# A mixture-of-experts layer on eight cores: the x1 rows are added when an expert block begins

## The chip, the cores and the metric

The program runs on all 8 cores of one Trainium2 chip, each core on its own 2048 tokens. The metric is the device time of the slowest core in microseconds (us), as a median over runs. Engines are named as in the profile: PE is TensorE's matrix product and PEld its weight load, DVE is VectorE, ACT is ScalarE, POOL is GpSimd, SP is SyncE.

## What is computed

The reference is one layer: windowed attention with a residual and a layer norm, then a mixture of 8 experts (the best 2 for each token) with a residual and a second layer norm. The input is x of [2, 8192, 1024].

```python
x = _layernorm(x + attention(x, w_qkv))            # called x1 below
gate_probs = softmax(x @ Wg + bg)
topk_probs, topk_idx = top_k(gate_probs, 2)
topk_probs = topk_probs / sum(topk_probs)          # the two weights of a token sum to 1
h = gelu(x @ W1[e] + b1[e])                        # 1024 -> 4096, for each expert e
y = h @ W2[e] + b2[e]                              # 4096 -> 1024
x = _layernorm(x + weighted sum of the token's two y)
```

## The kernel before

**First part (to about 410 us).** Attention by windows of 128 tokens; its results are normalized to x1, written as bf16 rows to a DRAM table `x1rows` [2048, 1024], and turned into gate logits. DVE then ranks the tokens by expert and makes tables: `xid` (which x1 row stands in which place of which block), `wid` (which expert's weights block b needs) and so on.

**Expert part.** The 4096 pairs of token and expert are laid out in NBLK = 39 blocks of 128 rows, ordered by expert. The 4096 hidden columns are cut into NSL = 8 slices. The weights of slice s lie in `slot[s]`, 128x8192 bf16 (slot 0 has 1024 columns more, the bias b2). A unit (b, s) is one block with one slice: 32 matmuls of the first product (`first_product`, L612), gelu on ACT (L716), 8 matmuls of the second product (`second_product`, L623) into one of two pairs of PSUM banks `ps_y`, and two additions on DVE (`add`, L978), which gather the block's result in `y_acc` (f32, RY = 6 buffers). For slice 0 `add` takes the bias b2 from slot 0 in place of the accumulator. When the eighth slice is added, SP stores the block to a DRAM table `yrows` (L332, 512 KB).

The order of the 312 units is written out in `UNITS`: blocks overlap, so that a slice's weights are used by block b and five units later the next slice by the same block. Every engine walks the same list. At unit n:

- PE does `prep` for the blocks whose PREP_AT is n (eight transposes of the gathered rows `xg`, L600), then the first product of unit n, then the second product of unit n-1.
- DVE does `prep` (a copy of the transposes to `xb`, L956, and the bias b1), then `add(n - 1)`, and in the last stage `combine` and `deviation`.
- POOL issues `rows(b)` where ROWS_AT[b] is n (an indirect DMA of 128 x1 rows of bf16 into `xg`, two buffers, L409; it waits until the block two before is transposed), then the last stage's moves, then waits for the unit's second product and issues the indirect load of the same slice for block b+1 (L471). Where the expert stays the same, its index is out of bounds and nothing is moved. All these DMAs are in one POOL queue.

**Last stage.** From unit 208 on (about 1175 us) finished blocks are turned into output rows between the units, 16 tiles of 128 tokens in an order in which both rows of a token are already stored (`stok`, `spos`, `sgw`: token, the two places, the two weights). At G_AT[j] POOL issues three gathers (`last_rows`, L434, L437, L440): the tile's x1 rows (bf16, 256 KB), and its two rows of `yrows` (f32, 512 KB each). Ahead of them it waits for the store of block 23+j. At C_AT[j] DVE does `combine(j)`: two operations of 1024 columns, ya = ya * w0 + x1 (L1068) and yb = yb * w1 + ya (L1072), one unit later `deviation(j)` (L1079 to L1101, mean and variance and a root by steps); ACT scales (`finish`, L723), and POOL scatters the rows to the output (L450). The tiles 0 to 12 use the buffers `tya`, `tyb`, `tx1` (two each), the last three lie in weight slots that are no longer needed (named w in the profile). The last three tiles' G_AT are 307, 310 and 314, around the last unit, 311.

Of the kernel before, what the change touches and what calls it, by code (L numbers as in the profile page):

```python
# [22 lines left out]
SLW = 8192  # L23
# [4 lines left out]
NP = NW * 8  # L28

NBLK = 39  # L30
RY, RX, RB = 6, 6, 8

# [63 lines left out]
UNITS = [(b, s) for _, b, s in UNITS]  # L96
# [1 line left out]
AT = {u: n for n, u in enumerate(UNITS)}  # L98

PREP_AT = [max(0, AT[b, 0] - (6 if b >= 4 else 2)) for b in range(NBLK)]  # L100
ROWS_AT = [max(0, PREP_AT[b] - 14, PREP_AT[b - 2] if b >= 2 else 0) for b in range(NBLK)]
assert all(ROWS_AT[b] < PREP_AT[b] for b in range(2, NBLK))


# [13 lines left out]
def build_nc():  # L118
# [23 lines left out]
    def sem(name):  # L142
        return P.enter_context(nc.semaphore(name))

    def sems(name, n):
        return [sem(f"{name}{i}") for i in range(n)]

    def sb(stk, name, shape, dt):
        return stk.enter_context(nc.sbuf_tensor(name, shape, dt))
# [18 lines left out]
        sem("gap_done"), sem("gexp_done"), sem("gw_done"))  # L168

    xg_in, b1_in, b1_set, xb_turned, xb_kept = (  # L170
        sems("xg_in", 2), sem("b1_in"), sem("b1_set"), sem("xb_turned"), sem("xb_kept"))
    h_done, h_kept, y_done, y_kept, y_st = (
        sem("h_done"), sem("h_kept"), sem("y_done"), sem("y_kept"), sems("y_st", RY))

    key_done, rank2_done, hot2_done, tab2_done, order_done = (
        sem("key_done"), sem("rank2_done"), sem("hot2_done"), sem("tab2_done"), sem("order_done"))
    ya_in, yb_in, x1_in = sems("ya_in", 4), sems("yb_in", 4), sems("x1_in", 4)
# [99 lines left out]
    tx1 = sb(stk_T, "tx1", [128, 2, D], BF16)  # L277
    stk_T.close()

    stk_X = ExitStack()  # L280
    sb(stk_X, "below", [128, 5632], F32)
    xg = sb(stk_X, "xg", [128, 2, D], BF16)
    xb = sb(stk_X, "xb", [128, RX, 8, 128], BF16)
    hT = sb(stk_X, "hT", [128, 3, 4, 128], BF16)
    b1s = sb(stk_X, "b1s", [128, RB, 32], F32)
# [5 lines left out]
    def last_tiles(j):  # L291

        if j < NW - 3:
            return tya[:, j % 2, :], tyb[:, j % 2, :], tx1[:, j % 2, :]
        s = slot[j - (NW - 3)]
        return s[:, 0:2048].bitcast(F32), s[:, 2048:4096].bitcast(F32), s[:, 4096:4096 + D]

    pstk = ExitStack()
    ps_s = pstk.enter_context(nc.psum_tensor("ps_s", [128, 4, 512], F32))
# [34 lines left out]
    def gpsimd_program(e):  # L334
# [69 lines left out]

        def rows(b):

            if b >= 2:
                e.wait_ge(xb_turned, b - 1)
            e.indirect_dma_start(out=xg[:, b % 2, :], out_offset=None, in_=x1d,  # L409
                                 in_offset=bass.IndirectOffsetOnAxis(ap=xid[:, b:b + 1], axis=0),  # L410
                                 bounds_check=last_t, oob_is_err=False).then_inc(xg_in[b % 2], 16)

        e.wait_ge(sc_done, NP)
        first_expert(7)
# [2 lines left out]
        e.wait_ge(x1_st[1], 16 * (NW // 2))  # L417
        def last_rows(j):

            ya, yb, x1t = last_tiles(j)  # L420
            if j == 0:
                e.wait_ge(order_done, 1)
                for b in range(NBLK - NW - RY + 1, NBLK - NW):
                    e.wait_ge(y_st[b % RY], 16 * (b // RY + 1))
            b = NBLK - NW + j
            e.wait_ge(y_st[b % RY], 16 * (b // RY + 1))
            if j >= 4:
                e.wait_ge(o_st[j % 4], 16 * (j // 4))
            if j >= NW - 3:
                e.wait_ge(y_done, 2 * AT[NBLK - 1, j - (NW - 3)] + 2)  # L430
                e.wait_ge(y_kept, 2 * AT[NBLK - 1, j - (NW - 3)] + 2)
            elif j >= 2:
                e.wait_ge(o_st[(j - 2) % 4], 16 * ((j - 2) // 4 + 1))
            e.indirect_dma_start(out=x1t, out_offset=None, in_=x1d,  # L434
                                 in_offset=bass.IndirectOffsetOnAxis(ap=stok[:, j:j + 1], axis=0),
                                 bounds_check=last_t, oob_is_err=False).then_inc(x1_in[j % 4], 16)
            e.indirect_dma_start(out=ya, out_offset=None, in_=yd[0:128 * (b + 1), :],  # L437
                                 in_offset=bass.IndirectOffsetOnAxis(ap=spos[:, 0, j:j + 1], axis=0),
                                 bounds_check=last_y, oob_is_err=False).then_inc(ya_in[j % 4], 16)
            e.indirect_dma_start(out=yb, out_offset=None, in_=yd[0:128 * (b + 1), :],  # L440
                                 in_offset=bass.IndirectOffsetOnAxis(ap=spos[:, 1, j:j + 1], axis=0),
                                 bounds_check=last_y, oob_is_err=False).then_inc(yb_in[j % 4], 16)
# [37 lines left out]
    def tensor_program(t):  # L480
# [112 lines left out]


        def prep(b):
            t.wait_ge(xg_in[b % 2], 16 * (b // 2 + 1))
            if b:
                t.wait_ge(xb_kept, b)
            for dc in range(8):
                mm = t.transpose(ps_x[:, dc, :], xg[:, b % 2, 128 * dc:128 * dc + 128], I_b)  # L600
            mm.then_inc(xb_turned, 1)

        def first_product(n):
# [61 lines left out]
    def scalar_program(s):  # L665
# [52 lines left out]
            a.then_inc(h_kept, 1)  # L718

        def finish(j):  # L720
            ya, yb, x1t = last_tiles(j)
# [12 lines left out]
    def vector_program(v):  # L734
# [217 lines left out]
        def prep(b):  # L952
# [13 lines left out]
            v.drain()  # L966
            v.reduce_sum(out=b1s[:, b % RB, :], in_=b1t[:], axis=AX.X).then_inc(b1_set, 1)

        def add(n):
            b, s = UNITS[n]  # L970
            if s == 0 and b >= RY:
                v.wait_ge(y_st[b % RY], 16 * (b // RY))
            if s:
                v.wait_ge(y_kept, 2 * AT[b, s - 1] + 2)
            for dh in range(2):
                acc = y_acc[:, b % RY, 512 * dh:512 * dh + 512]
                v.wait_ge(y_done, 2 * n + dh + 1)
                v.tensor_tensor(out=acc, in0=ps_y[:, 2 * (n % 2) + dh, :],  # L978
                                in1=acc if s else slot[0][:, SLW + 512 * dh:SLW + 512 * dh + 512],
                                op=ALU.add).then_inc(y_kept, 1)  # L980


        def bc16(x):
# [78 lines left out]


        def combine(j):
            ya, yb, x1t = last_tiles(j)
            v.wait_ge(x1_in[j % 4], 16 * (j // 4 + 1))
            v.wait_ge(ya_in[j % 4], 16 * (j // 4 + 1))
            v.scalar_tensor_tensor(out=ya, in0=ya, scalar=sgw[:, 0, j:j + 1], in1=x1t, op0=ALU.mult,  # L1068
                                   op1=ALU.add).then_inc(sum1_done, 1)
            v.wait_ge(yb_in[j % 4], 16 * (j // 4 + 1))  # L1070
            v.wait_ge(sum1_done, j + 1)
            v.scalar_tensor_tensor(out=yb, in0=yb, scalar=sgw[:, 1, j:j + 1], in1=ya, op0=ALU.mult, op1=ALU.add)  # L1072
# [32 lines left out]
        for n in range(NU):  # L1105
# [2 lines left out]
                nxt += 1  # L1108
            if n:
                add(n - 1)  # L1110
            if n == SORT_AT[0]:
                order_keys()
            if n == SORT_AT[2]:
# [101 lines left out]
```

## Time and profile before

| | |
|---|---|
| median of 3 runs | 1628.25 us (1626.65 to 1820.27) |
| profiled execution's own time | 1625.53 us |
| its span (slowest core, core 3) | 1624.0 us |
| spans of the 8 cores | 1595.4 to 1624.0 us |
| DVE, ACT, POOL busy | 53%, 39%, 32% of the span |
| DMA moved | 223.50 MB, mean 138 GB/s |

A span is the time from a core's first to its last instruction. In the rows below "busy" is the time in which an engine worked, "idle before" the time that it stood still ahead of those instructions, with what ended it: "issue" means that nothing that the profile shows was waited for. Rows of a timeline give start, duration, engine, line, operation, output<-input and the count of merged instructions, and in brackets the idle time ahead.

### The profile page before, as it was taken

The page shows a single profiled execution, that of the slowest core. Times are in us where ns is not written, and L with a number is a line of the kernel's source. Part 1 is how long each engine was busy: PE and PEld are TensorE (multiplying, and loading weights), DVE is VectorE, ACT ScalarE, POOL GpSimd, SP SyncE. Part 2 cuts the span into 40 slices and gives each one's busy share as a digit, 9 for nine tenths or more (in the row PEclk, how much of TensorE's full clock was granted, in tenths as well). Part 3 has the DMA queues.
Part 4 walks back from the last instruction along what each step waited for, and adds up shares of the span by engine and source line. Part 5 has one row for each costly group of instructions (what it writes and reads, how often), then busy time and mean ns, then how long its engine had stood idle before and what let it go on. Part 6 is the DMA issues. An engine that isn't in the chain of part 4 may idle for free.

```text
span 1624.0 us, 45002 instructions; the slowest of 8 cores (1595.4 to 1624.0 us)
## 1 busy us (share of the span) xinstructions
PE 1474.4 (91%) x16777; PEld 1094.7 (67%) x16777; DVE 868.7 (53%) x1613; ACT 626.5 (39%) x1940; POOL 518.7 (32%) x487
## 2 busy tenths in 40 slices
PE   4899999993899999999999999999999999989881
PEld 3677777772577777777777777777767666766560
DVE  1677788876344544444444444444455555655544
ACT  0577777772132333332333333333333233333231
POOL 2033333331232322323233332322344343343231
PEclk9999999995999999999999999999999999999896
DMA  9755432136406676767867686687789788977633
GB/s 172 118 104 110 92 94 54 41 74 123 85 15 131 143 140 142 162 133 151 164 144 144 140 162 143 144 163 144 144 202 195 177 200 193 202 175 180 159 131 116
DMA packets 70272, 223.50 MB, mean 138 GB/s; under 512 B 40176, under 2 KB 40688, under 8 KB 61616
## 3 DMA queue, kind: packets, MB, share of 16 engines
q0 software_dynamic: 59408, 187.37, 58.9%
q1 hardware_dynamic: 10656, 33.25, 5.6%
q8 instruction: 143, 2.34, 0.6%
q14 instruction: 65, 0.53, 0.1%
HBM read 1391.51 MB, written 33.03 MB: 877 GB/s over the span
## 4 chain that ended last, share of the span: by engine, by line
PE 80%; DMA 6%; issue 4%; ACT 4%; DVE 3%; DVEq 1%; POOL 1%; ACTq 0%; POOLq 0%; SPq 0%
PE ps_h L612 33%; PE ps_y L623 32%; PE ps_f L494 5%; PE ps_f L499 3%; DMA w<-wf,wid 3%; PE ps_t L540 2%; DMA wA<-wq 2%; ACT probs L674 2%; ACT pT L682 1%; PE ps_s L525 1%; PE ps_x L600 1%; PE ps_av L555 1%; DVE nmax L777 1%; DMA w<-yrows,spos 1%; DVEq L799 1%
## 5 line engine op out<-in xcount | busy, mean ns | idle before, releaser
L716 ACT ACTIVATE hT<-ps_h,b1s 128x128 bf16<-128x128 f32 x1248 | 356.5, 368 | 791.4 <-PE ps_h L612 696.2
L978 DVE TENSOR_TENSOR y_acc<-ps_y,y_acc 128x512 f32<-128x512 f32 x546 | 372.0, 690 | 486.4 <-PE ps_y L623 461.5
L612 PE MATMUL ps_h<-xb,w 128*128 128x128 bf16 x6240 | 389.8, 221 | 30.4 <-issue 15.9
L612 PEld LDWEIGHTS ps_h<-xb,w 128*128 128x128 bf16 x6240 | 368.2, 99 | 73.0 <-issue 37.4
L623 PE MATMUL ps_y<-w,hT 128*128 128x512 bf16 x1560 | 371.6, 381 | 3.5 <-DVE y_acc L978 1.6
L471 POOL DMA_INDIRECT w<-wf,wid x190 | 189.7, 998 | 481.4 <-PE ps_y L623 342.3
L623 PEld LDWEIGHTS ps_y<-w,hT 128*128 128x128 bf16 x1560 | 144.8, 98 | 144.7 <-issue 8.4
L612 PEld LDWEIGHTS ps_h<-xb,wA 128*128 128x128 bf16 x3744 | 219.0, 98 | 32.4 <-issue 5.5
L612 PE MATMUL ps_h<-xb,wA 128*128 128x128 bf16 x3744 | 229.2, 219 | 4.1 <-issue 4.1
L623 PE MATMUL ps_y<-wA,hT 128*128 128x512 bf16 x936 | 224.0, 382 | 0.5 <-DVE y_acc L978 0.4
L471 POOL DMA_INDIRECT wA<-wf,wid x114 | 112.8, 989 | 236.3 <-PE ps_y L623 218.8
L674 ACT ACTIVATE probs<-ps_s,nmax 128x384 bf16<-128x384 f32 x256 | 147.2, 583 | 69.9 <-DVE nmax L777 64.7
L494 PE MATMUL ps_f<-xt_s,wA 128*128 128x256 bf16 (+1 forms) x1152 | 147.6, 275 | 26.3 <-DMA wA<-wk 14.6
L623 PEld LDWEIGHTS ps_y<-wA,hT 128*128 128x128 bf16 x936 | 87.4, 99 | 86.3 <-issue 4.9
L494 PEld LDWEIGHTS ps_f<-xt_s,wA 128*128 128x128 bf16 x1152 | 103.0, 100 | 60.5 <-issue 48.3
L777 DVE TENSOR_REDUCE nmax<-ps_s 128x2 f32<-128x768 f32 x128 | 121.9, 953 | 20.7 <-PE ps_s L525 7.3
L682 ACT COPY pT<-ps_t 128x768 bf16<-128x768 bf16 x128 | 102.8, 804 | 11.7 <-PE ps_t L540 11.7
L978 DVE TENSOR_TENSOR y_acc<-ps_y,w 128x512 f32<-128x512 f32 x78 | 53.3, 691 | 95.0 <-PE ps_y L623 67.8
L374 POOL TENSOR_TENSOR xpre<-xpre,attn 128x512 f32<-128x512 f32 x31 | 39.2, 1263 | 197.8 <-DVE attn L789 175.2
L499 PE MATMUL ps_f<-wA,xt_s 128*128 128x256 bf16 x576 | 74.3, 273 | 7.9 <-DVE Lg L771 2.9
L540 PE MATMUL ps_t<-cb_s,probs 128*128 128x128 bf16 x768 | 64.2, 220 | 12.6 <-ACT pT L682 8.8
L499 PEld LDWEIGHTS ps_f<-wA,xt_s 128*128 128x128 bf16 x576 | 53.8, 98 | 21.3 <-issue 14.8
(169 smaller groups left out, 898.0 us busy)
## 6 DMA issues: line engine op xcount, KB each, us to landing
yrows<-y_acc SPq DMA_DIRECT2D x39, 512.0 KB
xpre<-xr SPq DMA_DIRECT2D x16, 512.0 KB, 5.2
w<-wf POOLq DMA_DIRECT2D x4, 2048.0 KB
wA<-wf POOLq DMA_DIRECT2D x3, 2048.0 KB
xt_s<-xT POOLq DMA_DIRECT2D x9, 512.0 KB, 5.5
x1rows<-x1b SPq DMA_DIRECT2D x16, 256.0 KB, 3.0
w<-wf,wid POOLq DMA_INDIRECT x190
w<-wf POOLq DMA_DIRECT2D x1, 2304.0 KB
```

The source lines that it names most:

```text
L374: e.tensor_tensor(out=xpre[:, w % 3, 512 * half:512 * half + 512], in0=xpre[:, w % 3, 512 * half:512 * half + 512], in1=attn[:, hb % 2, :] ...
L471: e.indirect_dma_start(out=slot[s], out_offset=None, in_=wfd[s], in_offset=bass.IndirectOffsetOnAxis(ap=wid[:, b + 1:b + 2], axis=0), boun ...
L494: mm = t.matmul(bank[:, 0:c1 - c0], wt[:, a // 2, dc, 128 * (a % 2):128 * (a % 2) + 128], xt_s[:, c % 3, dc, c0:c1], start=(dc == 0), stop ...
L499: mm = t.matmul(bank[:, 0:256], xt_s[:, c % 3, dc, 128 * half:128 * half + 128], wv_s[:, a // 2, dc, 256 * (a % 2):256 * (a % 2) + 256], s ...
L540: mm = t.transpose(ps_t[:, 384 * a + 128 * j:384 * a + 128 * j + 128], probs[:, n % 3, a, 128 * j:128 * j + 128], I_b)
L612: mm = t.matmul(ps_h[n % 2][:, fc, :], slot[s][:, 512 * dc + 128 * fc:512 * dc + 128 * fc + 128], xb[:, b % RX, dc, :], start=(dc == 0), s ...
L623: mm = t.matmul(ps_y[:, 2 * (n % 2) + dh, :], hT[:, n % 3, fc, :], slot[s][:, 4096 + 1024 * fc + 512 * dh:4096 + 1024 * fc + 512 * dh + 51 ...
L674: s.activation(out=probs[:, n % 3, a, :], in_=ps_s[:, 2 * (n % 2) + a, 0:384], func=AF.Exp, bias=nmax[:, n % 4, a:a + 1], scale=1.0, accum ...
L682: s.copy(out=pT[:, n % 3].rearrange("p a k -> p (a k)"), in_=ps_t[:, 0:768]).then_inc(pt_kept, 1)
L716: a = s.activation(out=hT[:, n % 3, fc, :], in_=ps_h[n % 2][:, fc, :], func=AF.Gelu, bias=b1s[:, b % RB, 4 * sl + fc:4 * sl + fc + 1])
L777: v.reduce_max(out=nmax[:, n % 4, :], in_=ps_s[:, 2 * (n % 2):2 * (n % 2) + 2, 0:384], axis=AX.X, negate=True).then_inc(max_done, 1)
L978: v.tensor_tensor(out=acc, in0=ps_y[:, 2 * (n % 2) + dh, :], in1=acc if s else slot[0][:, SLW + 512 * dh:SLW + 512 * dh + 512], op=ALU.add ...
```

## The change

Each block's accumulator now starts from x1 + b2 in place of b2: a new DVE operation `base(b)`, 128x1024, adds the gathered rows in `xg` and the bias in slot 0 when unit (b, 0) begins, behind `add(n - 1)`. Both rows of a token then hold x1 once; their two weights sum to 1. `add` for slice 0 reads `y_acc` as for the other slices. `xg` has three buffers (RG = 3) and is freed by `base(b)` as well as by the transposes, and ROWS_AT follows from that. `last_rows` issues two gathers in place of three, `combine` begins with ya = ya * w0 (tensor_scalar) and waits for one DMA less, and the tiles `tx1` and their semaphores go.

```diff
-ROWS_AT = [max(0, PREP_AT[b] - 14, PREP_AT[b - 2] if b >= 2 else 0) for b in range(NBLK)]
+ROWS_AT = [max(0, PREP_AT[b] - 14, AT[b - RG, 0] + 1 if b >= RG else 0) for b in range(NBLK)]
...
-    xg = sb(stk_X, "xg", [128, 2, D], BF16)
+    xg = sb(stk_X, "xg", [128, RG, D], BF16)
...
         def rows(b):
 
-            if b >= 2:
-                e.wait_ge(xb_turned, b - 1)
-            e.indirect_dma_start(out=xg[:, b % 2, :], out_offset=None, in_=x1d,
+            if b >= RG:
+                e.wait_ge(xb_turned, b - RG + 1)
+                e.wait_ge(y_base, b - RG + 1)
+            e.indirect_dma_start(out=xg[:, b % RG, :], out_offset=None, in_=x1d,
                                  in_offset=bass.IndirectOffsetOnAxis(ap=xid[:, b:b + 1], axis=0),
...
-            e.indirect_dma_start(out=x1t, out_offset=None, in_=x1d,
-                                 in_offset=bass.IndirectOffsetOnAxis(ap=stok[:, j:j + 1], axis=0),
-                                 bounds_check=last_t, oob_is_err=False).then_inc(x1_in[j % 4], 16)
...
+        def base(b):
+
+
+            v.wait_ge(w_in[0], 16 * (b + 1))
+            if b >= RY:
+                v.wait_ge(y_st[b % RY], 16 * (b // RY))
+            v.tensor_tensor(out=y_acc[:, b % RY, :], in0=xg[:, b % RG, :], in1=slot[0][:, SLW:SLW + D], op=ALU.add
+                            ).then_inc(y_base, 1)
+
         def add(n):
             b, s = UNITS[n]
-            if s == 0 and b >= RY:
-                v.wait_ge(y_st[b % RY], 16 * (b // RY))
             if s:
                 v.wait_ge(y_kept, 2 * AT[b, s - 1] + 2)
+            else:
+                v.wait_ge(y_base, b + 1)
             for dh in range(2):
                 acc = y_acc[:, b % RY, 512 * dh:512 * dh + 512]
                 v.wait_ge(y_done, 2 * n + dh + 1)
-                v.tensor_tensor(out=acc, in0=ps_y[:, 2 * (n % 2) + dh, :],
-                                in1=acc if s else slot[0][:, SLW + 512 * dh:SLW + 512 * dh + 512],
-                                op=ALU.add).then_inc(y_kept, 1)
+                v.tensor_tensor(out=acc, in0=ps_y[:, 2 * (n % 2) + dh, :], in1=acc, op=ALU.add).then_inc(y_kept, 1)
...
-            v.wait_ge(x1_in[j % 4], 16 * (j // 4 + 1))
             v.wait_ge(ya_in[j % 4], 16 * (j // 4 + 1))
-            v.scalar_tensor_tensor(out=ya, in0=ya, scalar=sgw[:, 0, j:j + 1], in1=x1t, op0=ALU.mult,
-                                   op1=ALU.add).then_inc(sum1_done, 1)
+            v.tensor_scalar(out=ya, in0=ya, scalar1=sgw[:, 0, j:j + 1], scalar2=None, op0=ALU.mult
+                            ).then_inc(sum1_done, 1)
...
             if n:
                 add(n - 1)
+            if UNITS[n][1] == 0:
+                base(UNITS[n][0])
```

## Rows read from the trace of the kernel before

**Rows 1.** The page: head, busy times of PE, and the chain by engine

```profile
span 1624.0 us, 45002 instructions; the slowest of 8 cores (1595.4 to 1624.0 us)
PE 1474.4 (91%) x16777; PEld 1094.7 (67%) x16777; DVE 868.7 (53%) x1613; ACT 626.5 (39%) x1940; POOL 518.7 (32%) x487
...
PE 80%; DMA 6%; issue 4%; ACT 4%; DVE 3%; DVEq 1%; POOL 1%; ACTq 0%; POOLq 0%; SPq 0%
```

**Rows 2.** Stretches: length, busy us (instructions) by engine, PE clock, DMA share, GB/s

```profile
600.00:1160.00 560.00, 558.99 (x6425) 411.09 (x6422) 243.79 (x381) 178.37 (x624) 175.06 (x176) 1.00 0.73 148
1160.00:1490.00 330.00, 312.62 (x3466) 225.99 (x3465) 184.63 (x348) 108.53 (x350) 131.84 (x133) 0.98 0.85 190
1490.00:1590.00 100.00, 84.55 (x873) 58.08 (x870) 52.21 (x105) 28.59 (x91) 34.88 (x35) 0.95 0.58 151
1590.00:1624.00 34.00, 0.00 (x0) 0.00 (x0) 14.60 (x35) 3.72 (x3) 6.06 (x6) 0.55 0.28 100
```

**Rows 3.** Waits of PE from 1160 to 1600 us: total, times, longest

```profile
PE ps_h L612 <- issue: 19.8, 30, 1.3
PE ps_h L612 <- DMA w<-wf,wid: 7.4, 2, 5.4
...
PE ps_y L623 <- DVE y_acc L978: 1.2, 3, 0.4
```

**Rows 4.** Waits of PE from 600 to 1160 us

```profile
PE ps_h L612 <- issue: 0.2, 1, 0.2
```

**Rows 5.** Timeline of POOL around one train of gathers

```profile
1489.86 1.00 POOL L434 DMA_INDIRECT tx<-x1rows,stok  x1 [2.92 <-DMA yrows<-y_acc]
...
1493.17 0.99 POOL L440 DMA_INDIRECT tyb<-yrows,spos  x1 [0.27 <-issue]
1494.43 0.99 POOL L471 DMA_INDIRECT w<-wf,wid  x1 [0.27 <-issue]
```

**Rows 6.** Timeline of PE behind that train, and near the end

```profile
1498.21 0.38 PE L612 MATMUL ps_h<-xb,w 128*128 128x128 bf16 x4 [1.10 <-issue]
1499.70 1.17 PE L612 MATMUL ps_h<-xb,w 128*128 128x128 bf16 x18 [1.11 <-issue]
1501.30 3.52 PE L623 MATMUL ps_y<-w,hT 128*128 128x512 bf16 x8 [0.44 <-DVE y_acc L978]
...
1513.70 3.57 PE L612 MATMUL ps_h<-xb,w 128*128 128x128 bf16 x32 [5.37 <-DMA w<-wf,wid]
...
1583.36 1.95 PE L612 MATMUL ps_h<-xb,w 128*128 128x128 bf16 x32 [1.99 <-DMA w<-wf,wid]
```

**Rows 7.** The chain that ended last, near the end: start, us, what

```profile
1574.22 8.72 DMA w<-yrows,spos
...
1592.87 2.67 DMA yrows<-y_acc
...
1596.46 1.03 POOL w L434
...
1597.76 1.00 POOL w L437
...
1599.03 5.51 DMA w<-yrows,spos
```

**Rows 8.** Groups of DVE instructions by form: count, busy us, mean ns, idle before

```profile
L1068 DVE SCALAR_TENSOR_TENSOR tya<-tya,sgw,tx 128x1024 f32<-128x1024 f32 x13 | 16.9, 1302 | 0.0
...
L1072 DVE SCALAR_TENSOR_TENSOR tyb<-tyb,sgw,tya 128x1024 f32<-128x1024 f32 x13 | 16.7, 1285 | 1.5
...
L829 DVE TENSOR_SCALAR x1b<-xpre,mv 128x1024 bf16<-128x1024 f32 x1 | 0.8, 812 | 0.1
```

**Rows 9.** Timeline of DVE where the last block begins

```profile
1531.61 0.69 DVE L978 TENSOR_TENSOR y_acc<-ps_y,w 128x512 f32<-128x512 f32 x1 [0.53 <-PE ps_y L623]
```

**Rows 10.** The page's group of POOL's weight loads

```profile
L471 POOL DMA_INDIRECT w<-wf,wid x190 | 189.7, 998 | 481.4 <-PE ps_y L623 342.3
```

**Rows 11.** Groups of POOL instructions from 600 to 1160 us: the xg gathers

```profile
L409 POOL DMA_INDIRECT xg<-x1rows,xid x19 | 19.1, 1003 | 5.1 <-issue 5.1
```

More of the change, by code:

```diff
@@ L30 @@
 NBLK = 39
-RY, RX, RB = 6, 6, 8
+RY, RX, RB, RG = 6, 6, 8, 3
 def first_pair(p):
@@ L170, in build_nc @@
     xg_in, b1_in, b1_set, xb_turned, xb_kept = (
-        sems("xg_in", 2), sem("b1_in"), sem("b1_set"), sem("xb_turned"), sem("xb_kept"))
-    h_done, h_kept, y_done, y_kept, y_st = (
-        sem("h_done"), sem("h_kept"), sem("y_done"), sem("y_kept"), sems("y_st", RY))
+        sems("xg_in", RG), sem("b1_in"), sem("b1_set"), sem("xb_turned"), sem("xb_kept"))
+    h_done, h_kept, y_base, y_done, y_kept, y_st = (
+        sem("h_done"), sem("h_kept"), sem("y_base"), sem("y_done"), sem("y_kept"), sems("y_st", RY))
     key_done, rank2_done, hot2_done, tab2_done, order_done = (
         sem("key_done"), sem("rank2_done"), sem("hot2_done"), sem("tab2_done"), sem("order_done"))
-    ya_in, yb_in, x1_in = sems("ya_in", 4), sems("yb_in", 4), sems("x1_in", 4)
+    ya_in, yb_in = sems("ya_in", 4), sems("yb_in", 4)
     sum1_done, nmr_done, o_done, o_st = sem("sum1_done"), sem("nmr_done"), sem("o_done"), sems("o_st", 4)
@@ L276, in build_nc @@
     tyb = sb(stk_T, "tyb", [128, 2, D], F32)
-    tx1 = sb(stk_T, "tx1", [128, 2, D], BF16)
     stk_T.close()
@@ L293, in last_tiles @@
         if j < NW - 3:
-            return tya[:, j % 2, :], tyb[:, j % 2, :], tx1[:, j % 2, :]
+            return tya[:, j % 2, :], tyb[:, j % 2, :]
         s = slot[j - (NW - 3)]
-        return s[:, 0:2048].bitcast(F32), s[:, 2048:4096].bitcast(F32), s[:, 4096:4096 + D]
+        return s[:, 0:2048].bitcast(F32), s[:, 2048:4096].bitcast(F32)
     pstk = ExitStack()
@@ L405, in rows @@
         def rows(b):
-            if b >= 2:
-                e.wait_ge(xb_turned, b - 1)
-            e.indirect_dma_start(out=xg[:, b % 2, :], out_offset=None, in_=x1d,
+            if b >= RG:
+                e.wait_ge(xb_turned, b - RG + 1)
+                e.wait_ge(y_base, b - RG + 1)
+            e.indirect_dma_start(out=xg[:, b % RG, :], out_offset=None, in_=x1d,
                                  in_offset=bass.IndirectOffsetOnAxis(ap=xid[:, b:b + 1], axis=0),
-                                 bounds_check=last_t, oob_is_err=False).then_inc(xg_in[b % 2], 16)
+                                 bounds_check=last_t, oob_is_err=False).then_inc(xg_in[b % RG], 16)
         e.wait_ge(sc_done, NP)
@@ L418, in last_rows @@
         def last_rows(j):
-            ya, yb, x1t = last_tiles(j)
+            ya, yb = last_tiles(j)
             if j == 0:
@@ L595, in prep @@
         def prep(b):
-            t.wait_ge(xg_in[b % 2], 16 * (b // 2 + 1))
+            t.wait_ge(xg_in[b % RG], 16 * (b // RG + 1))
             if b:
@@ L599, in prep @@
             for dc in range(8):
-                mm = t.transpose(ps_x[:, dc, :], xg[:, b % 2, 128 * dc:128 * dc + 128], I_b)
+                mm = t.transpose(ps_x[:, dc, :], xg[:, b % RG, 128 * dc:128 * dc + 128], I_b)
             mm.then_inc(xb_turned, 1)
@@ L720, in finish @@
         def finish(j):
-            ya, yb, x1t = last_tiles(j)
+            yb = last_tiles(j)[1]
             s.wait_ge(nmr_done, j + 1)
@@ L1064, in combine @@
         def combine(j):
-            ya, yb, x1t = last_tiles(j)
-            v.wait_ge(x1_in[j % 4], 16 * (j // 4 + 1))
+            ya, yb = last_tiles(j)
             v.wait_ge(ya_in[j % 4], 16 * (j // 4 + 1))
-            v.scalar_tensor_tensor(out=ya, in0=ya, scalar=sgw[:, 0, j:j + 1], in1=x1t, op0=ALU.mult,
-                                   op1=ALU.add).then_inc(sum1_done, 1)
+            v.tensor_scalar(out=ya, in0=ya, scalar1=sgw[:, 0, j:j + 1], scalar2=None, op0=ALU.mult
+                            ).then_inc(sum1_done, 1)
             v.wait_ge(yb_in[j % 4], 16 * (j // 4 + 1))
```

## The prediction

> **What bounds the kernel now.** I read the page from the top: the slowest core's span is 1624.0 us, TensorE (PE) is busy for 91% of it, and 80% of the chain that ended last is PE [rows 1]. So a change can pay only where PE doesn't run at its pace, or after its last matmul. The table by stretches says where that is [rows 2]. From 600 to 1160 us, with expert blocks alone, PE issues 6425 matmuls in 560 us, 11.47 in a microsecond, at a full clock. From 1160 to 1490 us, with the last stage's gathers between the blocks, it issues 3466, which at that pace are 302.1 us of work in 330: 27.9 us are lost. From 1490 to 1590 us it issues 873, worth 76.1 us: 23.9 us are lost. Then 34 us follow without a matmul. The last stage thus holds 51.8 us of lost PE time and a tail of 34 us, and the change touches both.
>
> What PE waits for in this stage [rows 3]: 7.4 us for weights (two waits), 1.2 us for VectorE (DVE), and 19.8 us in 30 gaps that no semaphore ended ("issue"). The other some 23 us of the 51.8 are matmuls that ran longer than usual, as behind the gaps [rows 6]: eight matmuls of the second product took 3.52 us at 1501.30 us, and the 32 at 1513.70 us took 3.57; the mean clock from 1490 to 1590 us is 0.95 [rows 2]. Before the last stage the same PE code has 0.2 us of such gaps in 560 us [rows 4].
>
> **The change part by part.** The span is 1624.0 us, the profiled execution's own time 1625.53, and the median of the runs shown 1628.25, 2.7 above it. The sum is made in differences, and these are taken off the median.
>
> (a) 16 gathers of x1 rows go, each 128 rows of 1024 bf16, 256 KB. Each is the first of three gathers in a train on GpSimd (POOL). Its issue takes 1.00 us (up to 1.03) and the next follows at least 0.27 us behind: the train of the tail starts its second gather 1.30 us after its first, and its third 1.27 after that [rows 7]. All these transfers and the weight loads share one POOL queue, so whatever stands behind comes at least 1.3 us earlier. For the bytes alone, 256 KB at 190 GB/s of this stage [rows 2] are 1.4 us; if that were wholly added to the issue the gain would be 2.7 us. The issue of one gather runs while another one moves, so I take 1.3 and keep 2.7 as the end.
>
> Where it pays, first: the weights that PE waited for at 1513.70 us were issued at 1494.43, directly behind the train that began at 1489.86 [rows 5, 6], and the load that PE waited for at 1583.36 us also stands behind a train. The waits are 5.37 and 1.99 us. Each shortens by 1.3: 2.6 us. Bounds: 0 (if the loads are limited by something else) and 2.7 + 1.99 = 4.7.
>
> Second, the gaps and the slow matmuls. 51.8 less 7.4 and 1.2 are 43.2 us that no named wait explains. They come with the trains: one starts at 1489.86, the gaps of about 1.1 us are at 1498.21 and 1499.70 [rows 5, 6]. An x1 gather is one of three issues and 256 of 1280 KB of a train (with the two gathers of 512 KB). Bounds: by issues a third, 14.4 us; by bytes a fifth, 8.6 us; and nothing, since the nearest row for such a gather by itself is the xg one, which has the same form and length, comes 19 times between 600 and 1160 us [rows 11], and goes with 0.2 us of gaps [rows 4]. I take 3 us, nearer to that row than to the byte share, because the shorter train should still spare some of it.
>
> The page of the profile lists an instruction queue in its DMA part. The Trainium skill, "Runtime: NRT & Kernel Launch", section on instruction fetch mechanics, says that an engine's instructions come in 16 KiB blocks through a DMA queue of their own and that crossing a block is mostly hidden. By that rule the gaps would not be a matter of x1's bytes and this term would be 0; by the rows the gaps are there (19.8 us) in the very stage where DMAs are dense. No row here decides between them, and the 3 us do not use the page.
>
> Third, the tail. The last store starts at 1592.87 us; POOL then issues x1, ya and yb, and yb lands 5.51 us after the start of its issue [rows 7]. Without x1 it comes 1.3 us earlier: 1.3 (to 2.7). The combine of the 14th tile, on the chain at 1574.22 [rows 7], also comes earlier, but it and the weight wait at 1583.36 must both shrink for the path to shorten, so this is the 1.3 already counted.
>
> (b) 39 new DVE additions (`base`), 128x1024, both inputs bf16 in SBUF, f32 out. No such row exists. Nearest: the 1024-wide product and sum of SBUF tiles, 1.285 us [rows 8]; from above, two of the 512-wide additions of 0.69 us [rows 9], 1.38; from below 0.81, if it ran like the 1024-wide tensor_scalar [rows 8]. I take 1.285: 39 x 1.285 = 50.1 us of DVE work. It lies behind the adds of one unit and before those of the next, and PE has two PSUM pairs for the result, so it is hidden by PE's own products; DVE is then busy for 1.3 us more per block, and for 0.8 more in the last stage, where (c) gives back 0.5. It waits for the block's own first weight slice, which the PE product before `add` already waited for, and for a store of six blocks earlier, as `add` did; queued behind it are DVE's adds, and behind those PE's next-but-one second product and the stores. It is dearest at the last block's start, where two combines stand three units apart: `add` there began after 0.53 us of DVE idle [rows 9], so 1.285 - 0.53 = 0.8 us of it is open, against which 0.5 us come back from (c). PE waited for DVE 1.2 us in the whole stage [rows 3]. I take 0, with 0 to 13 as bounds (rival 2 has the 13).
>
> (c) In `combine` the first operation changes from scalar_tensor_tensor (1.30 us) to tensor_scalar on f32; the nearest row is 0.81 us [rows 8]. 16 x 0.49 = 7.8 us of DVE. In the tail it lies ahead of yb's landing, so 0. The adds of a block's first slice read y_acc in place of the bias tile, with the same 512-wide form: 0.
>
> (d) xg has three buffers for two; `rows(b)` waits for two semaphores, the older transposes and `base(b-3)`. From block 7 on the issue is at the same unit as before, 20 units ahead of use, and `base(b-3)` ran 4 units ahead of it. POOL has by then waited for the y_done of the unit before, so this wait is always over. Blocks 4 and 5 are fetched one and two units earlier. Behind these waits in POOL's queue are weight loads, so a late one would be dear; none is. 0.
>
> Sum: 2.6 + 3 + 1.3 + 0 = 6.9, say 7 us less. 1628.25 - 7 = 1621 us (the profiled execution: 1625.53 - 7 = 1618.5). By all ends together: down 4.7 + 14.4 + 2.7 = 21.8 to 1606, up by 13 - 1.3 to 1640.
>
> **Rivals.** 1. The stalls belong to the y gathers and the stores, and only the tail gains: 1.3 to 3 us, 1626 us. For it: the harmless xg gathers [rows 4, 11]. Against it: the load at 1494.43 does stand behind the train [rows 5].
> 2. Slower: DVE becomes the bound in the last stage. The place is the 16 blocks that share their time with combines and deviations; the price 16 x 1.285 - 16 x 0.49 = 12.7 us; with 7 us of gains on the other side it ends at 1634, with none but the tail's 1.3 at 1640. It decides once DVE's adds of a unit end later than PE's start of the second product two units on. Against it: PE waited for DVE 1.2 us in 440 [rows 3], and DVE is busy 185 of 330 us there [rows 2].
> 3. The trains are what starves PE, by number of issues: -14.4 - 4.7 - 1.3 = -20, 1608 us.
> 4. The new tensor_scalar holds up POOL's weight transfers while it runs. 0.81 us, 16 times, is 13 us if each were on PE's path; POOL has 481 us of idle time before its 190 loads [rows 10], so at most the few late loads count and the gain is merely eaten: 1629. The Trainium skill, "SBUF — State Buffer", section on who interferes with whom, says that tensor_scalar in SBUF can take a port mode in which GpSimd cannot write descriptors; the trace agrees only that the form is fast (0.81 us for 1024 columns).
> 5. The change doesn't do what it says: x1 is counted in both gathered rows with weights that sum to one, so the sum is the same; the gathers leave the trace for certain, and no time hangs on this beyond rival 1's.
>
> **How the numbers follow.** Forecast (4 to 12 us less) 0.5; rival 1 0.22; rival 3 0.1; rival 4 0.08; rival 2 0.08; the rest 0.02. The range takes in rivals 1, 4 and most of 3, not 2: 1608 to 1632. Two per cent, about what a measurement of this kernel can tell from no change, are 32.6 us. Only what is beyond all my bounds reaches that: faster 0.02, same 0.96, slower 0.02.
>
> **What would show it.** No x1 gather in the trains, and trains 1.3 us shorter; last PE matmul to end of the span about 1.3 us less; waits of PE for weights under 6 us; "issue" gaps still near 17 us (under 12 would speak for rival 3); DVE some 42 us busier, waits of PE for DVE under 3 us (over 8 is rival 2); the pace between 600 and 1160 us unchanged. A change there, or a later first expert unit, would make the prediction wrong.

## The result and the profile after

| | before | after |
|---|---|---|
| median, 9 runs each | 1629.39 us | 1612.37 us |
| profiled execution's own time | 1625.53 us | 1613.46 us |
| its span, slowest core (core 3 in both) | 1624.0 us | 1611.5 us |
| mean span of the 8 cores | 1612.4 us | 1598.7 us |

Some executions fall in a slower state, with a lower clock on one die or both (before: 1820.27 us): medians are over all runs, ratios over the fast runs alone. The ratio of the two kernels is 0.9875 with a 95% interval of [0.9838, 0.9912]. The medians differ by 17.0 us; the ratio of 1629.39 us would be 20.4. The change is faster beyond doubt, by less than the 2% that were set as the bound of "faster", and by more than twice the 7 us of the forecast.

The page of the changed kernel, head and part 1 and the chain by engine, answers to [rows 1]:

```profile
span 1611.5 us, 45122 instructions; the slowest of 8 cores (1577.9 to 1611.5 us)
...
PE 1469.0 (91%) x16777; PEld 1093.2 (68%) x16777; DVE 904.4 (56%) x1652; ACT 626.6 (39%) x1940; POOL 542.7 (34%) x471
...
PE 80%; DMA 6%; issue 4%; DVE 4%; ACT 3%; DVEq 1%; another core or an unknown queue 1%; POOL 0%; ACTq 0%; POOLq 0%; SPq 0%
```

POOL has 16 instructions fewer and DVE 39 more. Still, POOL is busy for 24 us more; the last section comes back to that. The table by stretches of core 3 answers to [rows 2], cut at 1480 and 1575 us, since the last matmul now comes earlier:

```profile
600.00:1160.00 560.00, 559.76 (x6427) 411.49 (x6426) 266.15 (x401) 179.60 (x628) 194.58 (x176) 1.00 0.77 150
1160.00:1480.00 320.00, 307.16 (x3423) 221.48 (x3421) 186.74 (x344) 105.57 (x343) 135.73 (x122) 0.98 0.86 185
1480.00:1575.00 95.00, 85.11 (x953) 62.19 (x951) 54.58 (x112) 31.53 (x100) 30.94 (x31) 0.98 0.56 144
1575.00:1612.00 37.00, 4.09 (x25) 1.72 (x22) 17.44 (x48) 4.86 (x7) 6.65 (x7) 0.65 0.32 113
```

How to read it against the first table: the pace of the stretch without the last stage is the same, 6427 matmuls for 6425. From 1160 us on, take 11.47 matmuls in a microsecond as PE's pace again. In the first 320 us 3423 matmuls are 298.4 us of work, so 21.6 are lost; in the next 95 us it is 11.9; and the last 25 matmuls, 2.2 us of work, end 5.9 us after 1575. That is 37.2 us lost, against 51.8 less the half microsecond after the last matmul before. So some 14 us came back out of PE's stalls. The tail, from the last matmul's end (1580.87 us) to the end, is 30.6 us against 34.5: another 3.9. The two are 18, yet the span fell by 12.5, because core 3 stood 5.4 us further back when the stage began: it had 4401 matmuls left at 1160 us, and 4339 before. Most of that is there when its experts begin, 4.0 us later in this execution (418.6 us for 414.6). The prediction took a later first expert unit for a sign against it. It is scatter: on the mean of the eight cores the first unit begins at 411.8 us before and 413.5 after, and in the profiled executions of the experiments below at 411.1 to 413.1, with or without the change.

What PE of core 3 waits for from 1160 to 1590 us, against [rows 3]:

```profile
PE ps_h L609 <- issue: 11.6, 14, 1.6
PE ps_h L609 <- DMA w<-wf,wid: 4.6, 1, 4.6
PE ps_y L620 <- issue: 3.0, 6, 1.1
PE ps_y L620 <- ACT hT L713: 2.6, 2, 1.8
PE ps_y L620 <- DVE y_acc L984: 2.1, 3, 0.8
```

The gaps that nothing named ended fell from 19.8 us to 11.6 in the first product, and from 22.8 to 14.6 over all of PE's lines. Most of them can't be waits for weights: the kernel waits for a unit's weights once, ahead of the first of its 32 matmuls, and most of the gaps stand inside a product, as here behind the 29th and the 30th matmul (kernel before, core 3):

```profile
1300.98 2.03 PE L612 MATMUL ps_h<-xb,w 128*128 128x128 bf16 x29
1303.51 0.22 PE L612 MATMUL ps_h<-xb,w 128*128 128x128 bf16 x1 [0.51 <-issue]
1304.23 0.29 PE L612 MATMUL ps_h<-xb,w 128*128 128x128 bf16 x2 [0.51 <-issue]
```

They come with the trains: before, a cluster of them begins 3 to 7 us behind the start of each train from 1176 to 1572 us (this one at 1299.65). On the other die the loss has a name. Two of its cores, before and after, in the window 1160 to 1600 us:

```profile
core 6 of [0, 1, 2, 3, 4, 5, 6, 7], span 1619.4 us
engine line waited for: us in total, times, longest us
PE ps_h L612 <- DMA w<-wf,wid: 28.4, 7, 10.8
PE ps_h L612 <- DMA wA<-wf,wid: 4.7, 1, 4.7
...
core 7 of [0, 1, 2, 3, 4, 5, 6, 7], span 1602.1 us
engine line waited for: us in total, times, longest us
PE ps_h L612 <- DMA w<-wf,wid: 18.9, 5, 9.3
PE ps_h L612 <- DMA wA<-wf,wid: 9.9, 4, 5.0
```

The changed kernel:

```profile
core 6 of [0, 1, 2, 3, 4, 5, 6, 7], span 1610.7 us
engine line waited for: us in total, times, longest us
PE ps_h L609 <- DMA w<-wf,wid: 23.7, 7, 9.4
PE ps_h L609 <- DMA wA<-wf,wid: 3.7, 1, 3.7
...
core 7 of [0, 1, 2, 3, 4, 5, 6, 7], span 1591.5 us
engine line waited for: us in total, times, longest us
PE ps_h L609 <- DMA w<-wf,wid: 14.2, 4, 9.1
PE ps_h L609 <- DMA wA<-wf,wid: 6.5, 3, 3.2
```

PE of cores 4 to 7 has next to no "issue" gaps there; it waits for weights, 27.9 us on the mean of the four before and 19.4 after. The same change thus shortens two things: named waits for weights on one die, and on the other nameless gaps inside the products, 19.8 us on the mean of its four cores before and 13.3 after. Which die shows which is not fixed: in the experiments on a second chip (`base` twice, skipped gather, memset, trains one unit later) the gaps are on cores 4 to 7. The prediction read core 3 alone and took the 7.4 us of named waits for all that weights cost.

The tail, from the chain of the changed kernel, answers to [rows 7]:

```profile
1582.78 2.75 DMA yrows<-y_acc
...
1586.45 1.01 POOL w L434
...
1587.74 5.17 DMA w<-yrows,spos
```

Two issues stood between the store and the last landing, now one: from the store's start to the landing of yb it was 11.7 us (1592.87 to 1604.54) and is 10.1.

### The profile page after: what moved, and what is told of

Its sections match the earlier page's. It is cut to its first block, busy times and chain, and to the rows that moved or that the text cites. A ratio compares the mean times of both kernels' runs of the same rounds, so it can differ in the third digit from the quotient of the medians.

```text
span 1611.5 us, 45122 instructions; the slowest of 8 cores (1577.9 to 1611.5 us)
## 1 busy us (share of the span) xinstructions
PE 1469.0 (91%) x16777; PEld 1093.2 (68%) x16777; DVE 904.4 (56%) x1652; ACT 626.6 (39%) x1940; POOL 542.7 (34%) x471
## 2 busy tenths in 40 slices
DMA packets 68992, 219.31 MB, mean 136 GB/s; under 512 B 39920, under 2 KB 40432, under 8 KB 60336
## 4 chain that ended last, share of the span: by engine, by line
PE 80%; DMA 6%; issue 4%; DVE 4%; ACT 3%; DVEq 1%; another core or an unknown queue 1%; POOL 0%; ACTq 0%; POOLq 0%; SPq 0%
PE ps_h L609 32%; PE ps_y L620 32%; PE ps_f L491 6%; PE ps_f L496 3%; DMA w<-wf,wid 3%; PE ps_t L537 2%; ACT probs L671 2%; DMA wA<-wv 2%; PE ps_s L522 1%; ACT pT L679 1%; PE ps_x L597 1%; PE ps_av L552 1%; DVE nmax L774 1%; DMA yrows<-y_acc 1%; DVE y_acc L984 1%
## 5 line engine op out<-in xcount | busy, mean ns | idle before, releaser
L984 DVE TENSOR_TENSOR y_acc<-ps_y,y_acc 128x512 f32<-128x512 f32 x624 | 424.8, 691 | 534.4 <-PE ps_y L620 496.5
L609 PE MATMUL ps_h<-xb,w 128*128 128x128 bf16 x6240 | 386.5, 220 | 21.1 <-DMA w<-wf,wid 11.7
L609 PEld LDWEIGHTS ps_h<-xb,wA 128*128 128x128 bf16 x3744 | 219.5, 98 | 31.4 <-issue 4.6
L468 POOL DMA_INDIRECT wA<-wf,wid x114 | 144.0, 1264 | 238.2 <-PE ps_y L620 216.6
L774 DVE TENSOR_REDUCE nmax<-ps_s 128x2 f32<-128x768 f32 x128 | 121.9, 953 | 20.4 <-PE ps_s L527 7.1
L537 PEld LDWEIGHTS ps_t<-cb_s,probs 128*128 128x128 bf16 x768 | 48.4, 97 | 25.1 <-issue 23.1
```

The lines of the kernel that those rows point to most:

```text
L468: e.indirect_dma_start(out=slot[s], out_offset=None, in_=wfd[s], in_offset=bass.IndirectOffsetOnAxis(ap=wid[:, b + 1:b + 2], axis=0), boun ...
L537: mm = t.transpose(ps_t[:, 384 * a + 128 * j:384 * a + 128 * j + 128], probs[:, n % 3, a, 128 * j:128 * j + 128], I_b)
L609: mm = t.matmul(ps_h[n % 2][:, fc, :], slot[s][:, 512 * dc + 128 * fc:512 * dc + 128 * fc + 128], xb[:, b % RX, dc, :], start=(dc == 0), s ...
L774: v.reduce_max(out=nmax[:, n % 4, :], in_=ps_s[:, 2 * (n % 2):2 * (n % 2) + 2, 0:384], axis=AX.X, negate=True).then_inc(max_done, 1)
L984: v.tensor_tensor(out=acc, in0=ps_y[:, 2 * (n % 2) + dh, :], in1=acc, op=ALU.add).then_inc(y_kept, 1)
```

## The experiments

Ratios are to the kernel before on the same chip, with 95% intervals. The runs were made in three groups, each with runs of the kernel before (medians 1628.88, 1631.49 and 1623.69 us), so it is the ratios that compare across tables, not the medians. The change itself, measured ahead of them, is 0.9875 [0.9838, 0.9912].

**Which part of the change has the gain.** The first takes the kernel before and leaves its x1 gathers out; it has no `base` either, so x1 is missing from its output and only its time counts:

```diff
-            e.indirect_dma_start(out=x1t, ... in_=x1d, ...).then_inc(x1_in[j % 4], 16)
...
-            v.scalar_tensor_tensor(out=ya, in0=ya, scalar=sgw[:, 0, j:j + 1], in1=x1t, ...)
+            v.tensor_scalar(out=ya, in0=ya, scalar1=sgw[:, 0, j:j + 1], ...)
```

> The kernel before, with the 16 gathers of x1 rows left out and combine's first operation as after the change (tensor_scalar). It leaves the x1 residual out of the last stage, and has no base. Theory (all of the gain comes from the gathers that are gone, base is hidden): 0.987 to 0.990 of the time before, the same as after the change. Rival 1 (base costs something where it holds up GpSimd's weight issues, 39 x 0.93 us in the trace after): 0.980 to 0.984, clearly faster than the change. Rival 2 (part of the gain comes from the third xg buffer): 0.992 to 0.997.

The second takes the changed kernel and puts a gather of the same rows back in front of each train, into tiles that nothing reads but that `combine` waits for:

```diff
+            e.indirect_dma_start(out=spare_tile(j), ... in_=x1d, ...).then_inc(x1_in[j % 4], 16)
...
+            v.wait_ge(x1_in[j % 4], 16 * (j // 4 + 1))
```

> The kernel after, with the 16 gathers of x1 rows put back as the first of each train, into tiles that nobody reads; combine waits for them. Nothing is left out. Theory: the whole gain goes, 0.998 to 1.004 of the time before. Rival 1 (base costs something): over 1.005. Rival 2 (xg's third buffer or the shorter combine carry part): 0.992 to 0.996.

The third doubles `base`:

```diff
+            v.tensor_tensor(out=y_acc[:, b % RY, :], in0=xg[:, b % RG, :], in1=slot[0][:, SLW:SLW + D], op=ALU.add)
+            v.drain()
             v.tensor_tensor(out=y_acc[:, b % RY, :], in0=xg[:, b % RG, :], in1=slot[0][:, SLW:SLW + D], op=ALU.add
```

> The kernel after, with every base done twice (39 more additions of 1.22 us on DVE, the second behind a drain); the result is the same. Each also lies beside a weight issue of GpSimd, which took 1.9 us in place of 0.99 there. Theory (base is hidden, and so is the longer issue): within 0.002 of the change, 0.986 to 0.990 of before. Rival (base costs what the run without it seemed to show, 3 us): 0.990 to 0.993. If DVE were the bound in the last stage: over 0.997.

| | median | ratio |
|---|---|---|
| before, without the x1 gathers and `base` | 1607.49 | 0.9895 [0.9855, 0.9935] |
| after, with the gather back | 1627.39 | 1.0011 [0.9989, 1.0033] |
| after, `base` twice | 1615.16 | 0.9895 [0.9841, 0.9950] |

The gather put back takes the whole gain with it, and the gather taken out of the kernel before brings it without any of the rest. `base` costs nothing that can be resolved, absent, once or twice. The intervals reach 6 to 9 us to either side, so "nothing" means under some 10 us. Core 3 of the second kernel, its table by stretches and its waits of PE:

```profile
1160.00:1480.00 320.00, 298.86 (x3292) 214.45 (x3291) 181.06 (x334) 102.14 (x331) 138.34 (x128) 0.98 0.86 188
```

```profile
PE ps_h L617 <- issue: 19.5, 31, 1.2
PE ps_h L617 <- DMA w<-wf,wid: 9.7, 2, 7.3
```

The gaps of before are back, 19.5 us in 31, with 131 matmuls fewer than the changed kernel in the same 320 us (3292 for 3423; before it were 3352), 11.4 us of PE's work, while `base` and the three xg buffers are in place.

**What it is of a gather that costs.** Four kernels, each the changed one with a part of the gather added. The first gathers only 64 of the 1024 columns, 128 bytes in each of the 128 rows:

```diff
+    x1q = x1d.rearrange("t (k c) -> (t k) c", c=64)
+            e.indirect_dma_start(out=spare_tile(j)[:, 0:64], ... in_=x1q, ...).then_inc(x1_in[j % 4], 16)
```

> The kernel after, with the gather back as in the run beside it, but of 64 columns in place of 1024: 128 rows of 128 bytes, 16 KB for 256 KB, read from a narrower view of the same table. The issue, the descriptors and the place in the queue are the same, the bytes a sixteenth. If the issue and the place in GpSimd's order are what costs: as the full gather, 0.997 to 1.004 of before. If the bytes cost: as after the change, 0.986 to 0.990. Each half: 0.993.

The second issues the full gather with a bound of 0, so that nearly all rows are out of bounds and are skipped:

```diff
+            e.indirect_dma_start(out=spare_tile(j), ... in_=x1d, ...,
+                                 bounds_check=no_t, oob_is_err=False).then_inc(x1_in[j % 4], 16)
```

> The kernel after, with the x1 gather back as the first of each train, full rows, but with a bound of 0, so that all rows but token 0's are out of bounds and are skipped. GpSimd's issue, the place in its order and the semaphore are as with a real gather; almost nothing is read. The 128-byte gather cost as much as the full one. If what costs is the issue with its place in the order: 0.996 to 1.002 of before. If it is the moved rows as such, however small: as after the change, 0.986 to 0.990.

The third takes POOL's time without a DMA, in 13 of the 16 trains:

```diff
+                e.memset(tx1[:].rearrange("p a d -> p (a d)").bitcast(F32), 0.0).then_inc(x1_in[0], 1)
```

> The kernel after, with a memset of 128x1024 f32 by GpSimd in front of 13 of the 16 trains, into a tile that nobody reads: about a microsecond of GpSimd's time, and no DMA. If the late start of what stands behind in GpSimd's order is what costs: 0.994 to 1.0 of before. If it takes a DMA, or its rows: as after the change, 0.986 to 0.990.

The fourth moves the 256 KB without POOL: SP loads them as 128 rows in a row, behind the block's store, for 13 tiles:

```diff
+                e.dma_start(out=tx1[:, j % 2, :], in_=x1d[128 * j:128 * (j + 1), :]).then_inc(x1_in[j % 4], 16)
```

> The kernel after, with 256 KB of x1 rows per tile (13 of the 16 tiles) read by a plain DMA that SyncE issues behind the block's store, into tiles that nobody reads; combine waits for them. The bytes move in about the same time, but GpSimd issues nothing and its queue holds nothing more. If bytes on the 16 engines cost: 0.995 to 1.0 of before. If GpSimd's issue or its queue order costs: as after the change, 0.986 to 0.990.

| added to the changed kernel | median | ratio |
|---|---|---|
| gather of 16 KB | 1634.44 | 0.9984 [0.9952, 1.0016] |
| gather with its rows skipped | 1627.70 | 0.9970 [0.9939, 1.0001] |
| POOL busy for 0.95 us, no DMA | 1613.39 | 0.9885 [0.9849, 0.9920] |
| 256 KB through SP's queue | 1617.07 | 0.9933 [0.9906, 0.9960] |

A sixteenth of the bytes costs nearly what all of them do, 0.0109 of the time for 0.0136, and a gather that moves almost nothing 0.0095; the intervals of the three overlap, and all three lie above the changed kernel's. The timeline of POOL in the memset kernel (core 1, its slowest) shows that the weights behind the train are issued nearly as late as behind a third gather:

```profile
1480.91 0.95 POOL L438 MEMSET tx<- 128x1024 f32 x1 [1.30 <-DMA yrows<-y_acc]
1482.02 1.00 POOL L439 DMA_INDIRECT tya<-yrows,spos  x1 [0.15 <-issue]
1483.29 0.99 POOL L442 DMA_INDIRECT tyb<-yrows,spos  x1 [0.27 <-issue]
1484.55 0.99 POOL L473 DMA_INDIRECT w<-wf,wid  x1 [0.27 <-issue]
```

That is 3.64 us from the train's start to the weights' issue; with the gather back it is 3.79 (core 3, 1497.44 to 1501.23 us). In the changed kernel it is 2.51:

```profile
1487.84 0.99 POOL L434 DMA_INDIRECT tya<-yrows,spos  x1 [2.71 <-DMA yrows<-y_acc]
1489.10 0.99 POOL L437 DMA_INDIRECT tyb<-yrows,spos  x1 [0.27 <-issue]
1490.35 0.99 POOL L468 DMA_INDIRECT w<-wf,wid  x1 [0.27 <-issue]
```

The 1.1 us cost nothing that can be resolved (0.9885 for 0.9875). So the step on which the forecast's weight term rests, that weights issued 1.3 us earlier arrive 1.3 us earlier for PE, is not where the gain comes from. The last three trains have no memset, so this says nothing of the tail, where an issue stands on the path itself. What costs in the other trains is that a third indirect DMA is in POOL's queue, however little it moves. The page of the 16 KB kernel has the packets of the whole program:

```profile
DMA packets 69506, 219.59 MB, mean 134 GB/s; under 512 B 40176, under 2 KB 40944, under 8 KB 60848
```

The changed kernel has 68992 packets and 219.31 MB, and the kernels with the full gather and with the skipped one both 70274. Each full gather thus brings 80 packets, each skipped one 80 as well, all of them under 512 B, and each of 16 KB only 32, so that this run changes the packets too and not the bytes alone. Packets don't set the cost either: 32 cost 0.0109, 80 cost 0.0095 or 0.0136.

The traces show where a third gather in the train tells. On the die with the nameless gaps, their sum on the mean of its four cores is 19.8, 19.1 and 25.4 us in the kernels with three gathers in a train (before, gather back, 16 KB), and 7.1 to 13.3 in those with two (the change, before without the x1 gathers, `base` twice, memset, bytes by SP, and the gather apart, which follows). The stretch behind the last matmul is 34.7 to 35.7 us on the mean of eight cores in those three, and 31.0 to 33.6 in the others. This is one profiled execution of each.

The Trainium skill, "DMA: Bandwidth & Descriptors", section "Why small descriptors are slow", says that each descriptor carries a fixed overhead besides its bytes. An estimate from its figures (3 cycles a packet, 32 bytes a beat) gives a row of 128 bytes 7 cycles and one of 2048 bytes 67, a tenth. The 16 KB kernel shows far more than a tenth of the cost, 0.0109 for 0.0136, so the rule doesn't explain it and the measurement decides. The bytes by SP may cost something too: 0.9933 lies between the two ranges that were expected, and its interval meets the changed kernel's, so how much is not known.

**Whether it is the place in the train.** The x1 gather is put back three units ahead of its train, by itself, for all 16 tiles:

```diff
+            if n + 3 in G_AT:
+                j = G_AT.index(n + 3)
+                e.indirect_dma_start(out=tx1[:, j % 2, :], ... in_=x1d, ...).then_inc(x1_in[j % 4], 16)
```

> The kernel after, with the 16 gathers of x1 rows put back whole, but three units ahead of the train, so that a train is two gathers and the third stands alone between weight loads, as the xg gathers do. Full cost of a third gather in the train was 0.011 to 0.014 of the time. If the cost is the length of the train (three or more indirect DMAs back to back): 0.986 to 0.991 of before, as after the change. If each more indirect DMA costs in the last stage wherever it stands: 0.995 to 1.002.

It took 1617.05 us, 0.9957 [0.9926, 0.9987]. In the train the same gather costs 0.0136 (1.0011 less 0.9875), apart 0.0082. So a lone gather in this stage isn't free, as the xg ones between 600 and 1160 us had suggested; by the two ratios some two fifths of its cost belong to the place in the train, a rough share, since the two intervals only just don't meet, and part of it is the tail (33.6 us on the mean of eight cores apart, 35.5 in the train, 31.4 without). PE's nameless gaps of its core 3 are fewer even than in the changed kernel (9.1 us over all lines for 14.6), while the waits for weights are longer (9.3 for 4.6):

```profile
PE ps_h L621 <- DMA w<-wf,wid: 9.3, 4, 4.1
PE ps_h L621 <- issue: 8.0, 13, 1.1
PE ps_y L632 <- DVE y_acc L996: 3.6, 7, 1.2
```

**Whether the rest of the stall can be moved.** If two gathers in a row still starve PE, spreading them should bring more. Four orders of the changed kernel were tried. Weights ahead of the train within a unit (`last_moves(n)` behind the weights' `indirect_dma_start`):

```diff
-            last_moves(n)
...
+            last_moves(n)
```

> The kernel after, with GpSimd's moves of a unit (trains and scatters) behind that unit's weight load in place of ahead of it, so that each train starts one weight load later and the load is never behind the train of its own unit. If weights that stand behind a train cost, or the wait for the store ahead of them: 0.980 to 0.986 of before. If only the DMAs themselves cost: 0.986 to 0.990. The tail may lose 1 to 2 us.

Trains one unit later, `combine` in the same unit as before:

```diff
-    G_AT.append(AT[NBLK - NW + j, NSL - 1] + 3)
-    C_AT.append(max(G_AT[j] + (6 if j < 11 else 2), C_AT[j - 1] + 2 if j else 0))
+    G_AT.append(AT[NBLK - NW + j, NSL - 1] + (4 if j < 11 else 3))
+    C_AT.append(max(G_AT[j] + (5 if j < 11 else 2), C_AT[j - 1] + 2 if j else 0))
```

> The kernel after, with the trains of tiles 0 to 10 one unit later (G_AT + 4 in place of + 3, combine at the same unit as before), so that GpSimd waits less for the store of the block just finished before it can issue the weights behind. If GpSimd's wait for the store holds up weights: 0.982 to 0.986 of before, faster than the change by some 5 us. If the gathers themselves are the cost: as after the change, 0.986 to 0.990. If yb then comes late for combine: slower than the change.

The yb gather one unit behind ya:

```diff
+            if j >= 11:
+                second_rows(j)
...
+            if n - 1 in G_AT[:11]:
+                second_rows(G_AT.index(n - 1))
```

> The kernel after, with the yb gather of tiles 0 to 10 one unit behind the ya gather in place of next to it. Same DMAs, same bytes. If the length of the train costs: faster than the change, 0.980 to 0.985 of before. If the number of DMAs costs: as after the change, 0.986 to 0.990.

And both, the later train and the split:

> Both edits together: trains one unit later and split over two units (ya at +4, yb at +5, combine where it was). The later train alone gave 0.9845 of before against 0.9875 for the change, its PE gaps 14.6 us against 21.6 in the mean of the cores. If both add: 0.976 to 0.981. If they are the same cure: as the later train, 0.982 to 0.987.

| | median | ratio |
|---|---|---|
| weights first | 1611.27 | 0.9912 [0.9877, 0.9947] |
| trains one unit later | 1607.91 | 0.9845 [0.9781, 0.9908] |
| yb one unit behind ya | 1606.98 | 0.9877 [0.9813, 0.9941] |
| later and split | 1609.32 | 0.9890 [0.9839, 0.9940] |

None is separated from the change's 0.9875; weights first and the two edits together came out above all their expected ranges. In the kernel that is both later and split, the waits of PE on its slowest core show what took the place of the late weights:

```profile
PE ps_h L618 <- DMA w<-wf,wid: 17.4, 5, 7.5
PE ps_y L629 <- DVE y_acc L993: 8.9, 6, 3.2
```

DVE stands in `combine` for rows that land later (21.5 us for `tya` and `tyb`, 7.7 on the same core of the changed kernel), and PE's products wait behind it. With weights first it is the same (9.5 us for DVE in four waits on the slowest core). Trains one unit later have the lowest ratio and the lowest span of core 3 in a profiled execution, 1588.2 us, but its interval doesn't tell it from the change.

## Why the prediction was right in kind and short in size

The direction, the range (1608 to 1632) and "within 2%" held. Of the steps:

- **"Second, the gaps and the slow matmuls ... I take 3 us, nearer to that row than to the byte share"**: this is the step that failed, mis-sized by its choice between the bounds. The weights' 2.6 and this 3 are 5.6 us; core 3 won 14 there. The row that it leaned on, the lone xg gathers with 0.2 us of gaps in 560 us, was no model for a gather in the last stage, where 0.0082 of the time go for one that stands alone. Bytes, the prediction's other measure, are not what counts (16 KB cost nearly what 256 KB do). The number of indirect DMAs in the trains is, which was rival 3's measure and nearly its size (1608 us), and the sign that the prediction named for rival 3 came: the "issue" gaps of the first product are 11.6 us, under its 12. But GpSimd's time to issue them, which is how rival 3 and the forecast both came to their 1.3 us, is not (0.9885 with the memset).
- **Weights**: "Each shortens by 1.3: 2.6 us." Named waits on core 3 went from 7.4 to 4.6 us, 2.8 less. The sum fits by luck: one wait of 4.6 is left where there were 5.37 and 1.99, the memset shows that the 1.3 us of issue time are not what pays, and on core 0 these waits rose from 6.0 to 9.7. The term was also taken from one core; cores 4 to 7 had 27.9 us of such waits and won 8.5 on the mean.
- **The tail**: 1.3 us forecast, 3.9 measured. From the store's start to yb's landing it won 1.5, the forecast's term. The last matmul's end to the store's start fell from 3.4 to 1.9 us: by the chain DVE has an earlier tile's `deviation` in front of its last adds, and less of it was left, its rows having landed earlier; the prediction had put this under the same 1.3. The rest went from 19.5 to 18.6.
- **`base`**: 1.285 us each forecast, hidden. It took 1.216, was hidden, and doubled it still was; DVE's busy time rose by 35.7 us for "some 42". So much for rival 2, whose price was 12.7 us: another 47 us of DVE's work moved the ratio by 0.002. The two new forms in the changed kernel, `base` and the first operation of `combine`:

```profile
L972 DVE TENSOR_TENSOR y_acc<-xg,w 128x1024 f32<-128x1024 bf16 x39 | 47.4, 1216 | 0.0
...
L1071 DVE TENSOR_SCALAR tya<-tya,sgw 128x1024 f32<-128x1024 f32 x13 | 10.0, 769 | 0.0
```

- **`combine`, xg with three buffers**: 0.769 us for the tensor_scalar (0.81 forecast), and the pace from 600 to 1160 us is unchanged, both as said.
- **Rival 1** (only the tail, 1626 us) and **rival 5** (nothing) fall with the ratio's upper end, 0.9912. **Rival 4** (tensor_scalar holds up POOL) has its own row in the last section: an issue beside one took 0.99 us.
- **The instruction queue**: by the rule of the Trainium skill ("Runtime: NRT & Kernel Launch", instruction fetch mechanics) that block crossings are mostly hidden, the gaps would not have changed. On core 3 they fell from 22.8 to 14.6 us over all lines, and in the kernel with the gather back they are 22.8 again, 19.5 of them in the first product (19.8 before). So they depend on the gathers. Whether the instruction fetches are what the gathers delay was not tried.

What stays open: why an indirect DMA that moves 16 KB, or hardly anything, costs PE's time on both dies while 0.95 us of GpSimd's time doesn't, and what the gaps inside the products wait for. The experiments place the cost in one more indirect DMA of POOL's queue, more of it inside a train than apart, and no further.

## What to carry to other kernels

Where a queue of indirect DMAs feeds the bound engine, count those DMAs, not their bytes: one less in each of 16 trains was worth 1% here, and an add on an engine with slack was free in return. Read the waits of a core on each die before sizing a stall: here one die lost 19.8 us in nameless gaps, and the other 27.9 in named waits for weights. And a quiet row from a slack stretch says little about the same DMA in a dense one.

## What the runs showed of the hardware

**A DVE addition of two SBUF tiles stretches a DMA issue of GpSimd that begins behind it.** The group of POOL's issues that stand beside `base`, in the changed kernel:

```profile
L468 POOL DMA_INDIRECT wA<-wf,wid x114 | 144.0, 1264 | 238.2 <-PE ps_y L620 216.6 <-issue 10.9 <-remote 10.8
```

Before, the same group's mean was 989 ns and its sum 112.8 us; the difference, 31.2 us, is 0.80 us for each of the 39 blocks. One of them, and a stretch of the last stage, on the timeline:

```profile
727.18 1.22 DVE L972 TENSOR_TENSOR y_acc<-xg,w 128x1024 f32<-128x1024 bf16 x1
...
727.34 1.92 POOL L468 DMA_INDIRECT wA<-wf,wid  x1 [2.52 <-PE ps_y L620]
...
1232.53 0.77 DVE L1071 TENSOR_SCALAR tya<-tya,sgw 128x1024 f32<-128x1024 f32 x1
1232.58 0.99 POOL L468 DMA_INDIRECT w<-wf,wid  x1 [2.53 <-PE ps_y L620]
1233.41 1.28 DVE L1075 SCALAR_TENSOR_TENSOR tyb<-tyb,sgw,tya 128x1024 f32<-128x1024 f32 x1
1233.84 1.74 POOL L409 DMA_INDIRECT xg<-x1rows,xid  x1 [0.27 <-issue]
```

The issue beside `base` took 1.92 us in place of 0.99, the one beside the second operation of `combine` 1.74, and the one that began with the tensor_scalar 0.99. The order counts: of the 38 issues of this core that overlap a `base`, the 34 that begin 0.05 to 0.85 us behind its start took 1.23 to 2.03 us, and the four that begin ahead of it 0.99. So, too, before: an issue at 1226.92 us, 0.11 us ahead of the same form of `combine`, took 1.00. But not every form does it: twelve issues that begin 0.05 or 0.06 us behind the start of the first operation of `combine` before (L1068, also two SBUF tiles) took 0.98 or 0.99. This is where POOL's longer busy time comes from (24 us more with 16 gathers of 1.00 us fewer), and it cost nothing that showed, as GpSimd's time in a train did not. The Trainium skill, "SBUF — State Buffer", section "Who interferes with whom", says that a DVE instruction with two SBUF inputs contends with a GpSimd instruction that reads SBUF; the rows of `base` agree, those of L1068 don't. The same section infers that tensor_tensor leaves descriptor generation alone; here an issue beside `base`, a tensor_tensor, took up to 2.03 us in place of 0.99, and the measurement decides.

**An indirect DMA whose rows are skipped isn't free.** With the bound at 0 it cost 0.0095 of the time against the change's ratio, for the full gather's 0.0136, and it still has 80 packets. Those of each core's 304 weight issues whose index is out of bounds are of this kind; whether leaving them out would pay wasn't tried.
